# Windowed attention: the band mask moved from a VectorE pass into a TensorE matmul, with two score banks in turn

## What was changed

- A unit's scores of both heads go into one bank of 256 columns, bank 0 or bank 1 by the parity of u. Its 256 columns are first written by a bf16 matmul of the identity with the band mask (repeated for both heads), and the score matmuls accumulate onto it.
- The scores are issued in two parts: mask and head 0, then the values of unit u - 4, then, after a wait for the completion of the first part, head 1.
- At the first block of a sequence the matmul on a block before is left out.
- The values' matmuls are issued head by head, no longer alternating.
- VectorE only takes the negated maximum of both heads in one reduction, and then multiplies by the scale; it writes no masked scores. ScalarE's exponential reads the scores from the bank.
- The scores of unit u wait for the exponential of unit u - 2, no longer for the masking of u - 1. The wait for the transposes of u - 4, which frees the buffer in SBUF, moves from VectorE to ScalarE.

```diff
--- before.py
+++ after.py
@@ -1755,8 +1755,8 @@
                 e.memset(h[64:128, 512 * c:512 * c + 1], 0.0)
             e.tensor_copy(h[64:128, first:512 * c + 512], src[64:128, first - 1:512 * c + 511]).then_inc(*F.half_shifted.up(k))
 
-        def top(u):
-            return u // 16 % 2 == 0 and u % 4 == 0
+        def score_at(u):
+            return bank(u % 2, 256).rearrange("p (g t) -> p g t", g=2)
 
         TURNED = bank(2, 256).rearrange("p (g t) -> p g t", g=2)
 
@@ -1829,28 +1829,24 @@
                         mm(e, bank(k), *[(Wg("w2")[:, ts_(m)], GH[m]) for m in range(3)]).then_inc(*F.geglu_down.up((s, g)))
                         free[k] = F.geglu_x.on((s + g // 4, c))
 
-            def scores(u):
+            def scores(u, g):
                 c, r, i = unit(u)
-                z, P = c % 2, [slice(0, 64), slice(64, 128)]
-                own = lambda g: KH[P[g], r, z, 128 * i:128 * i + 64]
-                last = lambda g: own(g) if top(u) else KH[P[g], r, z, 128 * i - 64:128 * i] if i else KB[P[g], r, :]
-                for g in range(2):
-                    e.matmul(bank(g)[0:64, 0:64], QH[P[g], r, z, 128 * i:128 * i + 64], own(g), start=True, stop=True)
-                for g in range(2):
-                    e.matmul(bank(g)[64:128, 0:128], QH[P[g], r, z, 128 * i + 64:128 * i + 128], KH[P[g], r, z, ts_(i)], start=True, stop=True)
-                for g in range(2):
-                    t = e.matmul(bank(g)[0:64, 64:128], QH[P[g], r, z, 128 * i:128 * i + 64], last(g), start=True, stop=True)
-                return t
+                z, sv, top, P = c % 2, score_at(u), c % 2 == 0 and i == 0, slice(64 * g, 64 * g + 64)
+                q, k = QH[P, r, z, ts_(i)], KH[P, r, z, :]
+                if g == 0:
+                    e.matmul(bank(u % 2, 256), H["I"], H["BAND0" if top else "BAND"].unsqueeze(1).to_broadcast([128, 2, 128]), start=True, stop=False)
+                e.matmul(sv[0:64, g, 0:64], q[:, 0:64], k[:, 128 * i:128 * i + 64], start=False, stop=(g == 1 and top))
+                if not top:
+                    e.matmul(sv[0:64, g, 64:128], q[:, 0:64], k[:, 128 * i - 64:128 * i] if i else KB[P, r, :], start=False, stop=(g == 1))
+                return e.matmul(sv[64:128, g, :], q[:, 64:128], k[:, ts_(i)], start=False, stop=(g == 1))
 
             def values(u):
                 c, r, i = unit(u)
-                tb, tile, rows = PTR[u % 3], 4 * (c % 2) + i, slice(0, 64 if top(u) else 128)
-                d = [slice(128 * r + 64 * g, 128 * r + 64 * g + 64) for g in range(2)]
-                o = [bank(3)[64 * g:64 * g + 64, ts_(i)] for g in range(2)]
+                tb, tile, rows = PTR[u % 3], 4 * (c % 2) + i, slice(0, 64 if c % 2 == 0 and i == 0 else 128)
                 for g in range(2):
-                    e.matmul(o[g][:, 64:128], VH[:, tile, d[g]], tb[:, g, 64:128], start=True, stop=True)
-                for g in range(2):
-                    t = e.matmul(o[g][:, 0:64], VX[rows, i, d[g]], tb[rows, g, 0:64], start=True, stop=True)
+                    d, o = slice(128 * r + 64 * g, 128 * r + 64 * g + 64), bank(3)[64 * g:64 * g + 64, ts_(i)]
+                    e.matmul(o[:, 64:128], VH[:, tile, d], tb[:, g, 64:128], start=True, stop=True)
+                    t = e.matmul(o[:, 0:64], VX[rows, i, d], tb[rows, g, 0:64], start=True, stop=True)
                 return t
 
             def fill(n):
@@ -1870,12 +1866,8 @@
                         w.wait_ge(*F.head_sum.on((s, g, 7)))
                     if i == 0 and g % 2:
                         w.wait_ge(*F.head_tail.on((s, g)))
-                    if u:
-                        w.wait_ge(*F.win_masked.on((s, u - 1)))
-                    else:
-                        w.wait_ge(*free[0])
-                        w.wait_ge(*free[1])
-                    scores(u).then_inc(*F.win_score.up((s, u)))
+                    w.wait_ge(*(free[u] if u < 2 else F.win_exp.on((s, u - 2))))
+                    scores(u, 0).then_inc(*F.win_score_one.up((s, u)))
                 if 0 <= u - 4 < UNITS:
                     g, r, i = unit(u - 4)
                     w.wait_ge(*F.win_pt.on((s, u - 4)))
@@ -1884,6 +1876,9 @@
                         w.wait_ge(*free[3])
                     w.wait_ge(*F.win_vx.on((s, g, i)))
                     values(u - 4).then_inc(*F.win_pv.up((s, u - 4)))
+                if 0 <= u < UNITS:
+                    w.wait_ge(*F.win_score_one.on((s, u)))
+                    scores(u, 1).then_inc(*F.win_score.up((s, u)))
                 if 0 <= u - 4 < UNITS:
                     g, r, i = unit(u - 4)
                     if i == 3:
@@ -1901,7 +1896,7 @@
                 dense(second)
                 if u == -1:
                     fill(8)
-            free[0] = free[1] = F.win_masked.on((s, UNITS - 1))
+            free[0], free[1] = F.win_exp.on((s, UNITS - 2)), F.win_exp.on((s, UNITS - 1))
             free[2] = F.win_pt.on((s, UNITS - 1))
 
         def l1f_act(e, w, s, W0):
@@ -1915,11 +1910,13 @@
                     begin(w, s + 1)
                 if 0 <= u < UNITS:
                     g, r, i = unit(u)
-                    nm, pw = NM[u % 8], PW[u % 4]
+                    nm, pw, sv = NM[u % 8], PW[u % 4], score_at(u)
                     rq = RN[:, 64 * (g % 2) + 8 * i + 2 * r:64 * (g % 2) + 8 * i + 2 * r + 2]
                     w.wait_ge(*F.win_bias.on((s, u)))
+                    if u >= 4:
+                        w.wait_ge(*F.win_turned.on((s, u - 4)))
                     for z in range(2):
-                        t = e.activation(pw[:, z, :], pw[:, z, :], ACT.Exp, bias=nm[:, 2 + z:3 + z], scale=rq[:, z:z + 1], accum_out=nm[:, 4 + z:5 + z])
+                        t = e.activation(pw[:, z, :], sv[:, z, :], ACT.Exp, bias=nm[:, 2 + z:3 + z], scale=rq[:, z:z + 1], accum_out=nm[:, 4 + z:5 + z])
                     t.then_inc(*F.win_exp.up((s, u)))
                 if 0 <= u - 4 < UNITS and u % 4 == 3:
                     g, r, i = unit(u - 4)
@@ -1980,14 +1977,9 @@
                     nm, rq = NM[u % 8], RN[:, 64 * (g % 2) + 8 * i + 2 * r:64 * (g % 2) + 8 * i + 2 * r + 2]
                     w.wait_ge(*F.win_score.on((s, u)))
                     w.wait_ge(*F.head_root.on((s, g, 0)))
-                    if u >= 4:
-                        w.wait_ge(*F.win_turned.on((s, u - 4)))
-                    for z in range(2):
-                        t = e.tensor_tensor_reduce(out=PW[u % 4][:, z, :], in0=bank(z, 128), in1=H["BAND0" if top(u) else "BAND"], scale=1.0, scalar=-3.0e38,
-                                                   op0=ALU.add, op1=ALU.max, accum_out=nm[:, z:z + 1])
-                    t.then_inc(*F.win_masked.up((s, u)))
-                    w.wait_ge(*F.win_masked.on((s, u)))
-                    stt(e, nm[:, 2:4], nm[:, 0:2], -1.0, rq, ALU.mult, ALU.mult).then_inc(*F.win_bias.up((s, u)))
+                    e.tensor_reduce(nm[:, 0:2], score_at(u), AX.X, ALU.max, negate=True).then_inc(*F.dve_step.up())
+                    w.wait_ge(*F.dve_step.newest())
+                    e.tensor_tensor(nm[:, 2:4], nm[:, 0:2], rq, ALU.mult).then_inc(*F.win_bias.up((s, u)))
                 if 0 <= u - 1 < UNITS:
                     nm = NM[(u - 1) % 8]
                     w.wait_ge(*F.win_exp.on((s, u - 1)))
```

## What the kernel has to compute

```python
def local_attention(q, k, v):
    bq = q.reshape(b, h, w, WINDOW, d) * QK_SCALE        # WINDOW = 64
    bk = k.reshape(b, h, w, WINDOW, d)
    bv = v.reshape(b, h, w, WINDOW, d)
    bk, bv = (look_around(bk), look_around(bv))          # block before, own block
    ...
    sim = jnp.einsum('bhwid,bhwjd->bhwij', bq, bk)
    mask = (i < j) | (i > j + WINDOW) | (j == -1)
    sim = jnp.where(mask, -jnp.finfo(sim.dtype).max, sim)
    attn = jax.nn.softmax(sim, axis=-1)
    out = jnp.einsum('bhwij,bhwjd->bhwid', attn, bv)
...
x = x + o @ wo
h = shift_token(x)
...
h = (h - mu) / jnp.sqrt(var + 1e-05) * lg + lb
a, g = jnp.split(h @ w1 + b1, 2, axis=-1)
x = x + (a * gelu(g)) @ w2 + b2
```

## Where the time went without the edit

| | before |
|---|---|
| time, median of 3 (lowest to highest) | 4481.51 us (4480.15 to 4485.32) |
| profiled execution, its own time | 4480.15 us |
| its span in the trace | 4478.3 us, 63082 instructions |
| TensorE matmul (PE) busy | 3922.5 us, 88% |
| TensorE weight load (PEld) busy | 1897.2 us, 42% |
| VectorE (DVE) busy | 3042.6 us, 68% |
| ScalarE (ACT) busy | 2359.4 us, 53% |
| GpSimd (POOL) busy | 1224.9 us, 27% |
| granted TensorE clock, mean | 0.909 of full speed |

### Its profile

How to read it: one execution, slowest core, us unless ns; L and a number is a source line. 1 busy time by engine, 2 the same in 40 slices (tenths; PEclk the granted TensorE clock), 3 DMA queues, 4 the chain that set the end, 5 groups by cost and what they waited for, 6 DMA issues and landing times.

```text
span 4478.3 us, 63082 instructions
## 1 busy us (share of the span) xinstructions
PE 3922.5 (88%) x22638; PEld 1897.2 (42%) x22640; DVE 3042.6 (68%) x7970; ACT 2359.4 (53%) x4061; POOL 1224.9 (27%) x1835
## 2 busy tenths in 40 slices
PE   8899968998899988898886778899998999969999
PEld 5222345555432235555552324555554334433343
DVE  4899566878589968877345994566666883278732
ACT  3477644555447765555345553445443673326732
POOL 1100023333220013333112663111113233442334
PEclk8799978889879998988797998899997999979999
DMA  1100002111020011111000000000010100011000
GB/s 55 26 18 16 15 34 72 39 34 42 6 61 20 16 49 43 35 38 28 5 7 5 1 0 9 10 16 17 9 40 20 30 16 1 0 51 28 16 1 10
DMA packets 48336, 104.86 MB, mean 23 GB/s; under 512 B 15220, under 2 KB 15220, under 8 KB 46744
## 3 DMA queue, kind: packets, MB, share of 16 engines
q1 hardware_dynamic: 46872, 99.26, 8.1%
q10 hardware_dynamic: 1152, 1.57, 0.2%
HBM read 41.01 MB, written 1.05 MB: 9 GB/s over the span
## 4 chain that ended last, share of the span: by engine, by line
PE 54%; DVE 29%; ACT 7%; POOL 4%; issue 4%; DMA 1%; ACTq 1%; SPq 0%; POOLq 0%; DVEq 0%
PE PS L511 32%; DVE SM L1274 7%; PE PS L1184 7%; PE PS L1136 5%; PE PS L2743 3%; DVE AR L2547 3%; DVE AR L515 2%; PE PS L1166 2%; DVE AR L1986 1%; PE PS L538 1%; ACT PS L2491 1%; POOL SV L608 1%; ACT AR L518 1%; DVE TP L515 1%; DVE AR L596 1%
## 5 line engine op out<-in xcount | busy, mean ns | idle before, releaser
L511 PE MATMUL PS<-AR,WS 128*128 128x512 f32 (+1 forms) x2112 | 1068.8, 646 | 78.1 <-DVE AR L515 29.6
L1236 ACT ACTIVATE AR<-PS 128x1024 f32<-128x1024 f32 (+3 forms) x896 | 788.9, 931 | 206.0 <-PE PS L1166 201.7
L1274 DVE TENSOR_REDUCE SM<-PS 128x1 f32<-128x512 f32 x1280 | 803.7, 684 | 71.3 <-PE PS L1136 70.3
L518 ACT ACTIVATE AR<-PS 128x512 f32<-128x512 f32 (+6 forms) x600 | 368.7, 623 | 533.9 <-PE PS L511 410.1
L511 PEld LDWEIGHTS PS<-AR,WS 128*128 128x128 f32 (+1 forms) x2112 | 407.9, 204 | 546.8 <-issue 415.4
L1136 PE MATMUL PS<-AR 51*128 51x512 bf16 (+3 forms) x1792 | 508.2, 384 | 61.1 <-DVE SM L1274 16.2
L1184 PE MATMUL PS<-AR 128*32 128x512 f32 (+3 forms) x3584 | 447.6, 572 | 2.5 <-POOL AR L1326 1.9
L1922 ACT ACTIVATE AR<-AR,SM 128x128 f32<-128x128 f32 x512 | 248.3, 486 | 362.3 <-DVE SM L515 360.5
L1136 PEld LDWEIGHTS PS<-AR 51*128 51x128 bf16 x1792 | 133.2, 94 | 597.1 <-DVE SM L1274 407.4
L511 PE MATMUL PS<-AR,H 115*115 115x128 bf16 (+3 forms) x912 | 212.3, 311 | 104.4 <-DVE TP L2550 37.5
L2068 POOL TENSOR_TENSOR AR<-AR,SM 128x256 f32<-128x256 f32 x256 | 162.9, 636 | 486.9 <-DVE SM L1994 473.4
(11 more groups left out here) (320 smaller groups left out, 6969.4 us busy)
## 6 DMA issues: line engine op xcount, KB each, us to landing
TP<-RAW SPq DMA_DIRECT2D x512, 64.0 KB, 2.0
AR<-AR SPq DMA_DIRECT2D x720, 32.0 KB
WS<-wall SPq DMA_DIRECT2D x4, 3654.5 KB, 11.2
WS<-wall SPq DMA_DIRECT2D x8, 902.5 KB, 4.5
WS<-wall SPq DMA_DIRECT2D x2, 3334.5 KB, 11.0
WS<-wall SPq DMA_DIRECT2D x1, 2384.0 KB, 9.1
WS<-wall SPq DMA_DIRECT2D x1, 1543.5 KB, 6.2
AR<-AR ACTq DMA_DIRECT2D x48, 32.0 KB
```

Of the source, the lines that this page charges most:

```text
L511: t = e.matmul(o, l, r, start=(n == 0), stop=(n == len(pairs) - 1))
L518: return e.activation(o, i, ACT.Copy, scale=1.0)
L1236: e.activation(pv[:, :, off:512], sv[:, :, off:512], ACT.Exp, scale=scale).then_inc(*F.at_exp.up((s, u, p2)))
L1274: e.tensor_reduce(top, bank(ring(n + g), m), AX.X, ALU.max).then_inc(*F.at_max.up((s, k, i, rr, k0, g)))
```

## Measured

The kernel now needs 1.2% more time.

| | before | after |
|---|---|---|
| time, median (lowest to highest) | 4480.83 us (4477.44 to 4485.32) | 4534.21 us (4531.67 to 4536.81) |
| profiled execution, its own time | 4480.15 us | 4527.08 us |
| its span in the trace | 4478.3 us | 4525.2 us |
| two windowed stages, first to last score matmul | 453.6 + 455.1 = 908.7 us | 475.5 + 475.8 = 951.3 us |

The ratio is 1.0117, 95% interval 1.0101 to 1.0134: the changed kernel is slower by 1.2%. Of the 46.9 us by which the spans differ, 42.6 lie between the first and the last score matmul of the two stages.

A forecast was written before the change was run, and what follows sets the result against it. The prediction took both windowed stages as bound by TensorE, VectorE second: 4481 + 141 (added work) - 40 (removed wait) - 20 (clock, other idle time) = 4562 us, between 4490 and 4640; slower 0.81.

The forecast's parts named there:

- its largest term: Score matmuls of both windowed stages: split by head with a wait, they no longer overlap across heads, +0.38 us a unit.
- the removed wait gives back 40 us: Scores no longer wait for the previous unit's mask: two thirds of 63.9 us come back, -40 us.
- the masking matmul as a cost of 31 us: Ahead of each unit's scores on TensorE: masking matmul over 256 bf16 columns adds 0.12 us a unit.
- a busier TensorE and other idle time together 20 us: Windowed stages: a somewhat higher granted clock, and other idle time taking some of the added work, -20 us.
- the forecast sum of 141 us: Work added on TensorE's path by split heads, masking matmul and values: 0.55 us a unit, 141 us for 256 units.
- The values' order: Values' matmuls of each unit, issued in head order, lose overlap: +0.05 us a unit.
- left out as what sets the pace: VectorE: one reduction, estimated 0.4 us, replaces the masking pair, freeing 0.1 to 0.2 us a unit off the path.

## Looking back

### Why the prediction was right in direction and range, and where its steps were wrong

**The main cause of the slowdown is that the two heads' score matmuls are kept apart.** That alone, put into the kernel before (head 0, the values, a wait for head 0, head 1; each head in its old bank), made it slower by 2.2% (interval 1.8 to 2.6), 4572 us, more than the whole change (1.2%, 4534 us). In the chain of waits a pair of heads took 0.38 us; apart they take 0.38 and 0.37. The prediction had this as its largest term, 0.38 us more a unit, and that size holds. It isn't the order: three matmuls of one head and then three of the other, without a wait, took 4476 us against 4475. And it isn't mainly the values between the heads: with the same order, the wait kept and the values behind both, the kernel took 4549 us. These two kernels differ by the wait alone, so it is the wait that costs the time, and it keeps the heads from overlapping: the second head starts 0.52 us behind the first. The heads of the changed kernel share a bank; the Trainium skill, page "TensorEngine Tiling (Array Packing)", section "Restrictions and Gotchas", says that different row tiles can't access the same PSUM bank at the same time, by which the shared bank is what asks for the wait. No run here had both heads in one bank without the wait.

**The step that failed first: the removed wait gives back 40 us.** The prediction took two thirds of 64 us that the scores had stood behind the masking of the unit before. That 64 us was misread: it adds the idle time of TensorE's two sides. Its matmul side stood there for 23.0 us only (whole span); the other 40.9 us are idle time of its weight loads, which overlap the matmuls. Nor did the 23 us come back. With the heads apart and nothing else changed, 14.2 us of them were left. With two banks in turn added to that, so that the scores waited for the masking of u - 2 and no longer of u - 1, they were gone, but the kernel took 4602 us against 4572, and idle time in the stages was 58 us against 56: TensorE stood at other waits, such as the transposes' for VectorE's copy (7.3 us in the first stage against 3.7). What grew was the time lost to a lower clock, most of it in the second stage (0.83 against 0.88). TensorE's idle time did fall with the whole change, from 103 to 53 us, but with the heads apart alone it was already 56: the added work filled it. The second bank was not tried in a kernel whose heads still overlap.

**The step that failed second: the masking matmul as a cost of 31 us.** Its time on the chain was right (0.11 us, forecast as 0.12). Its effect on the kernel's time was not. Taken out of the changed kernel, it left 4573 us, 39 more, with a granted clock of 0.86 and 0.87 in the stages against 0.95. Added to the kernel before, it cost nothing (ratio 1.0003; clock 0.89 and 0.90 without, 0.91 and 0.92 with it). Added to the kernel with the heads apart, it took the time from 4572 to 4544 us and the clock from 0.81 and 0.88 to 0.91 and 0.93. Three pairs of kernels, one sign for the clock; in the two pairs with the heads apart no single execution crosses over (whole kernel 0.913 to 0.919 with it against 0.896 to 0.905, and 0.911 to 0.915 against 0.889 to 0.900). That last gain in time, 28 us, is at the edge of noise.

**The clock was mis-sized.** The prediction gave a busier TensorE and other idle time together 20 us. TensorE's work in the stages, by busy time x granted clock, grew by 133 us (721 to 854), close to the forecast sum of 141 us; the stages grew by 43. Of the other 90, 50 are idle time filled (103 to 53 us), and 40 are time no longer lost to the lower clock (85 to 45 us; the clock rose from 0.895 to 0.95). What was wrong was also the reason: a busier TensorE doesn't by itself get a higher clock. With the heads apart alone TensorE was busy for 94% of the stages, against 89% before, and its clock fell to 0.81 and 0.88, which lost 62 us more than before, nearly as much as the 72 us of added work. So two things move the clock here, in opposite directions: the heads apart lower it (over the whole kernel 0.889 to 0.900 in each execution, against 0.909 to 0.911), the masking matmul raises it. In the changed kernel without its masking matmul the clock fell to 0.50 behind 4 us with 2.79 us of busy time, and stayed there for 36 us in which TensorE shows no idle time at all; with the masking matmul such a fall was over in some microseconds. The Trainium skill, page "TensorE: Matmul & The Clock Gate", section "Part 1: The HAM clock gate", says that the default is the throttled state and that activity releases it; the fall behind idle time agrees, while the 36 busy microseconds at half clock show TensorE busy in the profile and not released. What released it with the masking matmul, no run here settles.

**The values' order** was forecast as a lost overlap of 0.05 us in each unit. Ordinary units lost nothing (0.39 us of values on the chain, before and after). In the 32 units at the first block of a sequence the values went from 0.53 to 0.97 us, since 128-row and 64-row matmuls alternate there: 14 us in sum, 0.05 us a unit on average. The size was right, the reason wasn't. With the old order the changed kernel took 4518 us, 16 less, within what the intervals allow to be noise.

**VectorE** was rightly left out as what sets the pace by itself: its reduction took 0.42 us (forecast 0.4), its busy time in the stages fell by 0.10 us a unit (713 to 687 us in sum), and it waited for scores more than before. That its relief gave something back is possible. The changed kernel without its masking matmul took 4573 us; the kernel before with the heads apart and two banks in turn took 4602. The first differs from the second in VectorE's shorter pass, ScalarE reading the bank, a bank that comes free with the exponential, a wait moved to ScalarE and the values' order; which of these gave the 29 us is open.

So 4562 us was 28 above the measured time: work forecast well, a return of 40 us that did not exist, and a return of about 90 us through filled idle time and the clock where 20 stood. That two errors of opposite sign left so small a difference is luck.

### What to carry to other kernels

Two heads' matmuls of 64 rows each ran side by side here as long as no wait stood between them; a layout in which one waits for the other cost a whole second pass, 0.37 us a unit, and should be priced before the saved work elsewhere. Read the granted clock of the stage beside its busy share: this kernel's small matmuls kept TensorE busy for 36 us on end at half clock, and a full-size matmul of 0.11 us a unit cost nothing in one kernel and came with less time in two. Read an idle time by engine before counting on it: of 64 us, only 23 were the matmul side's. And a wait that can be removed isn't a gain until the next wait on the same path is known: run the kernel with that wait alone taken away.

### What was not expected of the hardware

- TensorE at half clock for 36 us on end with 36.00 us of busy time (small score and value matmuls, norms and fp32 projections), in the changed kernel without its masking matmul.
- With one bf16 matmul over 256 columns with 128 x 128 weights per unit of about 3.7 us the granted clock of the stages was 0.95 instead of 0.86 and 0.87, and the kernel 39 us faster, though the matmul itself takes 256 x 0.11 = 28 us.
- Keeping the two heads apart lowered the granted clock of the stages from 0.89 and 0.90 to 0.81 and 0.88, although TensorE was busy for more of the time (94% against 89%).
- Alternating 128-row and 64-row matmuls cost about 0.22 us at each change: four pieces took 0.97 us, where two changes fewer took 0.53.
